# Second sequence prepared before the first maxima, and the opening transfers reordered, in a two-layer cross-attention kernel

## What was changed

All of sequence 1's nine preparation steps move from the opening turn to before it, on TensorE, ScalarE, VectorE and GpSimd alike. SyncE's queue now issues, in this order: the three key parts of sequence 0, the reads of their first half, the queries of sequence 1, the reads of the second half, the rows of ones, the key parts of sequence 1, the context of sequence 2, the stacked queries and keys of sequence 1, and then the mask and the other ones.

```diff
--- before.py
+++ after.py
@@ -488,7 +488,6 @@
         weight_banks = max_ps
 
         SPACED = (1, 4, 7, 10, 14, 22, 26, 30, 34)
-        RAMP_SPACED = tuple(HALF + 3 + 2 * m for m in range(PREP))
 
         class Slots:
 
@@ -522,8 +521,7 @@
 
         def prepared_at(b, s):
 
-            spaced = SPACED if b >= lo else RAMP_SPACED
-            return spaced.index(s) if prepares(b) and s in spaced else None
+            return SPACED.index(s) if prepares(b) and s in SPACED else None
 
         def part_at(b, s, j_first=3):
 
@@ -571,7 +569,7 @@
 
         def prepares(b):
 
-            return stacks(b)
+            return lo <= b and b + 2 < PREPARED
 
         def asks(b):
 
@@ -583,7 +581,7 @@
 
         def stacks(b):
 
-            return b + 2 < PREPARED and (b >= lo or layer == 0)
+            return b + 2 < PREPARED and b >= lo
 
         def of_slot(i):
 
@@ -602,7 +600,7 @@
                     if b + 3 < PREPARED and stacks(b):
                         sp.wait_ge(xs.prep_out, (b + 2) * PREP + 3)
                         xs.load_ctx(sp, A, b + 3)
-                    if b + 2 < hi:
+                    if b + 2 < hi and (b >= lo or layer == 1):
                         xs.stack_q(sp, b + 2)
                     if stacks(b):
                         stack_k(b + 2)
@@ -610,15 +608,19 @@
                 def stack_first_k():
 
                     halves = slice(0, PAIRS // 2), slice(PAIRS // 2, PAIRS)
-                    xs.write_k(sp, 0, k_parts, (0, 1))
-                    xs.await_k_written(sp, 0, (0,))
-                    xs.read_k(sp, 0, halves[0], xs.half_in, (0,))
-                    xs.write_k(sp, 0, k_parts, (2,))
-                    for part in (1, 2):
+                    xs.write_k(sp, 0, k_parts)
+                    for part in WHOLE_K:
                         xs.await_k_written(sp, 0, (part,))
                         xs.read_k(sp, 0, halves[0], xs.half_in, (part,))
+                    xs.write_q(sp, 1)
+                    xs.read_k(sp, 0, halves[1], xs.k_in[0])
                     xs.spread_ones(sp, 0)
-                    xs.read_k(sp, 0, halves[1], xs.k_in[0])
+                    xs.write_k(sp, 1, k_parts)
+                    sp.wait_ge(xs.prep_out, PREP + 3)
+                    xs.load_ctx(sp, A, 2)
+                    xs.read_q(sp, 1)
+                    xs.await_k_written(sp, 1)
+                    xs.read_k(sp, 1, slice(0, PAIRS), xs.k_in[1])
 
                 if layer == 0:
                     first.load_weights(sp, A, 0)
@@ -658,6 +660,7 @@
                     root(0)
                     root(1)
                     low(0)
+                    low(1)
                     pool.wait_ge(bo_scaled, 1)
                     add_bo(0)
                     add_bo(1)
@@ -845,6 +848,8 @@
                         prep(0, m)
                     first.turn_weights(nc, pe, 3, weight_banks)
                     q_product(1)
+                    for m in range(PREP):
+                        prep(1, m)
                     pe.wait_ge(first.made, first.MADE)
                     pe.wait_ge(first.w_out, 4)
                 for b in range(lo - 1, hi):
@@ -938,8 +943,14 @@
                         prep(0, m)
                     first.copy_weights(nc, act, 3, weight_banks)
                     first.gates(nc, act)
+                    for m in range(3):
+                        prep(1, m)
                     xs.read_q(act, 0)
                     act.wait_ge(first.sided, 2)
+                    for m in range(3, PREP):
+                        prep(1, m)
+                        for j in {4: (0,), 5: (1, 2)}.get(m, ()):
+                            middle(1, j)
                 for b in range(lo - 1, hi):
                     turn(b)
                 out_sums(hi - 1)
@@ -1103,6 +1114,8 @@
                     split_q(1)
                     split_q_rest(1)
                     xs.split_q_place(nc, dve, chains["query"], 1)
+                    for j in range(3):
+                        k_less_high(1, j)
                     dve.wait_ge(bo_in, 16)
                     dve.wait_ge(first.tanhed, 1)
                     nc.vector.tensor_scalar(bo[:, :], bo[:, :], tanh_g, None, ALU.mult).then_inc(bo_scaled, 1)
```

## The computation

```python
def _L0_xattn_ref(x1, x2, wq, wk, wv, wo, bo):
    q = (x1 @ wq.T).reshape(b, n, HEADS, HEAD_DIM).transpose(0, 2, 1, 3)
    k = (x2 @ wk.T).reshape(b, m, HEADS, HEAD_DIM).transpose(0, 2, 1, 3)
    v = (x2 @ wv.T).reshape(b, m, HEADS, HEAD_DIM).transpose(0, 2, 1, 3)
    dots = jnp.einsum('bhnd,bhmd->bhnm', q, k) * SCALE
    attn = jax.nn.softmax(dots, axis=-1)
    out = jnp.einsum('bhnm,bhmd->bhnd', attn, v)
    out = out.transpose(0, 2, 1, 3).reshape(b, n, DIM)
    return out @ wo.T + bo
...
x = x + jnp.tanh(g_xattn[0]) * _L0_xattn_ref(_layernorm(x, axis=-1), ctx_1024, ...)
x = x + jnp.tanh(g_ffn[0]) * _L0_ffn_ref(_layernorm(x, axis=-1), ...)
x = x + jnp.tanh(g_xattn[1]) * _L1_xattn_ref(_layernorm(x, axis=-1), ctx_1024, ctx_1024, mask_SxS2_bk0, ...)
x = x + jnp.tanh(g_ffn[1]) * _L1_ffn_ref(_layernorm(x, axis=-1), ...)
```

## The kernel as it stood

| what | before |
|---|---|
| median time | 711.95 us (lowest 711.65) |
| profiled execution: own time / span of its slowest core | 713.12 / 711.4 us |
| PE, DVE, ACT, POOL busy | 86%, 65%, 55%, 20% of the span |
| PE busy in the first ten slices of 17.8 us, in tenths | 5 1 9 9 1 9 9 9 9 9 |
| DMA busy in the same slices, in tenths | 5 9 8 6 9 4 9 1 8 9 |
| granted TensorE clock in the same slices, in tenths | 9 6 8 9 5 9 9 9 9 9 |

### Its profile

How to read it: one execution, slowest core, us unless ns; L and a number is a source line. 1 busy time by engine, 2 the same in 40 slices (tenths; PEclk the granted TensorE clock), 3 DMA queues, 4 the chain that set the end, 5 groups by cost and what they waited for, 6 DMA issues and landing times. The chain is left out here.

```text
span 711.4 us, 14460 instructions; the slowest of 8 cores (701.5 to 711.4 us)
## 1 busy us (share of the span) xinstructions
PE 612.1 (86%) x5125; PEld 372.8 (52%) x5125; DVE 462.9 (65%) x1366; ACT 392.7 (55%) x1005; POOL 139.1 (20%) x197
## 2 busy tenths in 40 slices
PE   5199199999998699999974899999999987996996
PEld 3155055455554366666641355555555545654876
DVE  5398078978785278888886867787777705554122
ACT  3137066767677467777750166665666653863341
POOL 3111000101002067676740011010000005300000
PEclk9689599999999799999985599999999996996999
DMA  5986949189487900000002013915900007000000
GB/s 143 164 115 120 127 95 133 49 140 184 75 149 132 109 1 2 1 2 1 1 2 69 14 55 90 107 22 116 127 3 1 3 1 219 19 2 0 1 1 12
DMA packets 32791, 46.37 MB, mean 65 GB/s; under 512 B 12350, under 2 KB 19654, under 8 KB 32720
## 3 DMA queue, kind: packets, MB, share of 16 engines
q1 hardware_dynamic: 30760, 44.67, 35.5%
q10 hardware_dynamic: 1960, 0.79, 0.7%
HBM read 34.74 MB, written 10.31 MB: 63 GB/s over the span
## 5 line engine op out<-in xcount | busy, mean ns | idle before, releaser
L899 ACT ACTIVATE x_probs<-x_exp_ps 128x400 f32<-128x400 f32 (+1 forms) x384 | 183.9, 505 | 112.5 <-PE x_exp_ps L761 106.1
L733 PE MATMUL x_max_ps<-x_k_st,x_q_st 96*100 96x512 bf16 (+1 forms) x384 | 154.2, 412 | 46.2 <-DMA x_k_st<-x_k_dram 29.8
L965 DVE TENSOR_REDUCE x_max_parts<-x_max_ps 100x1 f32<-100x512 f32 (+1 forms) x192 | 116.0, 653 | 50.1 <-PE x_max_ps L733 47.7
L962 DVE CUSTOM_DVE_ANT_0 x_piece_masked<-x_max_ps,x_mask_q 100x512 bf16<-100x512 f32 (+1 forms) x192 | 118.9, 656 | 39.4 <-PE x_max_ps L733 36.4
L761 PE MATMUL x_exp_ps<-x_q_st,x_k_st 102*128 102x200 bf16 (+1 forms) x768 | 130.3, 252 | 7.4 <-ACT x_probs L899 5.4
L761 PEld LDWEIGHTS x_exp_ps<-x_q_st,x_k_st 102*128 102x128 bf16 (+1 forms) x768 | 70.2, 100 | 65.1 <-ACT x_probs L899 21.4
L733 PEld LDWEIGHTS x_max_ps<-x_k_st,x_q_st 96*100 96x100 bf16 x384 | 49.3, 129 | 97.2 <-issue 25.9
L775 PE MATMUL x_o_ps<-x_probs,x_v 128*18 128x200 f32 x1536 | 84.7, 338 | 1.6 <-ACT x_probs L899 1.6
L757 PE MATMUL x_exp_ps<-x_mask_k,ident_bf 128*128 128x400 bf16 x192 | 65.7, 342 | 3.7 <-ACT x_probs L899 3.7
L646 POOL TENSOR_TENSOR x_k_parts<-x_k_rest,x_k_parts 128x512 bf16<-128x512 f32 (+1 forms) x24 | 26.3, 1100 | 180.1 <-ACT x_k_parts L884 180.1
L1457 ACT ACTIVATE cell_probs<-cell_s_ps,cell_neg_top 100x100 f32<-100x100 f32 x192 | 50.7, 354 | 0.2 <-DVE cell_neg_top L1508 0.2
(11 more groups left out here) (253 smaller groups left out, 941.5 us busy)
## 6 DMA issues: line engine op xcount, KB each, us to landing
x_k_st<-x_k_dram SPq DMA_DIRECT2D x42, 361.0 KB, 12.7
x_k_dram<-x_k_parts SPq DMA_DIRECT2D x24, 361.0 KB, 5.3
x_ctx_raw<-in_ctx SPq DMA_DIRECT2D x8, 704.0 KB
x_k_st<-x_k_dram SPq DMA_DIRECT2D x12, 180.5 KB, 6.5
x_q_st<-x_q_dram SPq DMA_DIRECT2D x42, 50.0 KB, 2.4
moe_w<-in_L_ffn_w SPq DMA_DIRECT2D x1, 2048.0 KB, 10.7
x_q_dram<-x_q_par SPq DMA_DIRECT2D x7, 150.0 KB, 2.2
cell_Wq<-in_L_ffn_Wq SPq DMA_DIRECT2D x1, 384.0 KB
```

The costliest lines, as they stand in the source:

```text
L733: nc.tensor.matmul(max_ps[i % 3][0:S, 0:w], q_st[r][0:SPLIT, h // 2, (h % 2) * S:(h % 2) * S + S], k_st[r][0:SPLIT, h // 2, c0:c0 + w], st ...
L899: nc.scalar.activation(probs[i % (2 * GROUP)][0:k, :], exp_ps[i % 2][0:k, 0:4 * S], ACT.Exp, scale=SCALE).then_inc(xs.exp_out, 1)
L962: nc.vector.tensor_tensor_reduce(piece_masked[:, i % 2, 0:w], piece, mask_q[:, c0:c0 + w], 1.0, LEAST, ALU.add, ALU.max, max_parts[:, h, j ...
L965: nc.vector.tensor_reduce(max_parts[:, h, j:j + 1], piece, AX_X, ALU.max).then_inc(xs.max_out, 1)
```

## Expected

The prediction took the opening to be bound by the keys' way through DRAM. The second wait would shrink from 16 to about 4 us and end 15 us sooner: 712 - 15 = 697 us, range 691 to 703 us.

## Timing with the edit

Faster: a run takes 1.4% less time than it did.

| | before | changed |
|---|---|---|
| median time | 711.8 us | 702.03 us |
| ratio of the times, 95% interval | | 0.9864 [0.984, 0.9888] |
| profiled execution: own time / span of its slowest core | 713.12 / 711.4 us | 701.21 / 699.5 us |
| spans of the eight cores | 701.5 to 711.4 us | 691.8 to 699.5 us |

A forecast was written before the change was run, and what follows sets the result against it.

The forecast's parts named there:

- the early parts: Opening, sequence 1 prepared in the first wait: its key parts are there by about 33 us, not written at 57.
- the landing: Sequence 1's keys arriving after read-back: set by the bytes in the queue, 39 us behind sequence 0's first half.
- the keys land near 72 us: Opening, sequence 1's stacked keys: in place about 39 us after sequence 0's first half, itself there by about 33 us.
- 5.6 MB: Queue behind sequence 0's first half: second half, written parts, context, queries and ones, and 2.17 MB read back; 39 us.
- TensorE would want them at about 68 us: Start of sequence 1's maxima: ramp loses three subtractions of some 0.68 us and begins a little earlier.
- a wait of 4 that was to stay: TensorE before sequence 1's first maximum: the second wait shrinks from 16 to about 4 us.
- in place by 33 us: Opening, first half of sequence 0's keys: estimated landed by about 33 us, with 5.6 MB queued behind it.
- The way to slower: Opening: preparation blocks engines, first maxima slip 10 us, sequence 1's reads land no sooner than 90 us; 716 us, chance 0.03.
- The shorter opening turn: Ramp of the opening: loses three subtractions of some 0.68 us each on VectorE.
- The chances: Whole kernel time: 0.53 faster by over 2%, 0.44 within 2%, 0.03 slower by over 2%.
- a queue at 120 GB/s: Slow case for the opening's transfers, at the low end of 120 to 176 GB/s: gain some 7 to 10 us.

## Review

### Why the prediction was right about the direction and too high in the gain

The prediction said 697 us (691 to 703), a gain of 15; measured were 702.03 us and a gain of 9.8, a ratio of 0.9864 [0.984, 0.9888].

- *The main cause.* TensorE stood 16.0 us for the second sequence's keys, and in the changed kernel it does not stand for them at all on any core. The parts of the keys are written from 33.19 us and not 57.15, and read back from 50.42 us and not 63.96. It takes both halves of the change: the early preparation with the old order of the transfers took as long as before (ratio 0.9993 [0.9947, 1.0039]), because the queue then stood 8.5 to 17.3 us for 0.15 MB of queries to reach DRAM before it issued key parts that had long been made; the new order with the old preparation was slower than before (1.0032 [1.0013, 1.0051]). The forecast laid the early parts to the preparation and the landing to the bytes in the queue; that the queue also waits, in its order, for each round trip through DRAM it did not say. In the kernel before it was so too: the last key part was made at 51.9 us, and the queue, which had stood 10.8 us for the queries, wrote the parts from 57.15.
- *That the keys land near 72 us* held. The six reads are issued from 50.42 to 52.7 us, and the slowest takes 20.1 us from issue to landing; if that is the last one, they are in at about 73 us. The forecast had added up 5.6 MB at an estimated 145 GB/s.
- *That TensorE would want them at about 68 us*, as the maxima would begin a little earlier: this step failed. The first maximum starts at 43.67 us on the slowest core where it was 34.56 on the slowest of before, 9.1 us later, and TensorE comes to the second sequence's keys at 78.3 us, after they have landed. The gain in the opening is then 16.0 less 9.1 plus 2.1 for the shorter opening turn (20.48 to 18.41 us from the first maximum to the first exponential), 9.0 us. The forecast had 15: 16 less a wait of 4 that was to stay, plus 3 for the earlier start.
- *What put it off.* Not the keys of the first sequence, which the forecast had in place by 33 us (the last read of their first half was issued at 27.5 us, and none of the six took over 9.1), but the queries of the first sequence, which it did not count, although TensorE stood 16.4 to 18.6 us for them on four of the eight cores of the kernel before. On the slowest core TensorE was busy with the preparation until 37.7 us and then stood 5.9 us for the queries. The preparation's own end hangs on them too: ScalarE stood 6.7 us, until 30.79, for their write to land and to issue their reads, before it cast the second sequence's keys. They are late by the order of the transfers: with the new order and the old preparation the first maxima started at 37.9 to 45.0 us, after waits of 18.0 to 23.8 us for the queries, and with the early preparation and the old order at 33.7 to 38.0 us, with no such wait over 0.6. Their write and their six reads go through the queue of ScalarE while SyncE's queue now fills the same DMA engines without a gap. With the reads of the keys' second half held until the queries had landed, the first maxima started at 35.3 to 38.8 us and waited for no queries. With the last three steps of the preparation put back behind the start of the maxima, TensorE was free at 26 us on one core and stood 18.2 us for the queries, to 44.24 us. The longest of the six reads took 6.9 us from issue to landing before and 13.4 after, on the slowest cores. The Trainium skill says, in "DMA: Bandwidth & Descriptors", section "Issuing engines are not separate DMA queues", that copies started by several engines run on the same 16 DMA engines and interleave; these runs agree. Why three of the eight cores got the queries 2 to 6 us later than the other five stays open.
- *The way to slower*, that the preparation blocks the engines and the first maxima slip by 10 us, came true in its size (9.1 us) and only in part in its cause: the preparation ended 3.2 us later than the first maximum of before, and the queries made the other 5.9. The keys landed near 73 us and not at 90. Putting the start right alone would not have brought 697 us either: with the second half held, waits of up to 4.4 us for the second keys came back, and the slowest core of a die took 699.5 us, with the edit and without it.
- *The shorter opening turn*, forecast about 2 us shorter without its three subtractions, became 2.1 us shorter, but not by them alone: with only the three value steps put back, which hold none of these subtractions, it took 19.6 to 19.9 us, against 18.2 to 18.4 with all steps moved.
- *The chances* put 0.53 on more than 2%; the change stayed below it, and the range held the time. That is partly luck: a gain of 7 to 10 us was the forecast for a queue at 120 GB/s, and the measured 9.8 us came with keys that landed as forecast and a start that did not.

### What to carry to other kernels

When a long wait is on transfers, follow each of them from the instruction that makes its data to the one that waits for it, the small ones too: here 0.3 MB of queries set the start of the maxima on the slowest cores once the large key transfers filled the DMA engines, although they were on another issuing queue. Here a queue that waited 8.5 to 17.3 us for one round trip through memory held back everything behind it, so issue writes whose data is ready before such a wait, and put between a write and its read back only what is needed first. And where a wait of 16 us vanishes and the time falls by 10, look at the start of the stage in front of it before looking for lost time behind it.

### What the runs showed of the hardware

Eight cores that run the same program on the same chip got the first 0.3 MB of stacked queries, which each of them waited for, and with it their first maximum, at 37.5 to 43.7 us; the metric takes the slowest core. In the profiled execution three cores (3, 4 and 7) were the late ones, and they had the three longest spans (697.1, 699.5 and 699.2 us; the others 691.8 to 695.4).

TensorE's clock stayed at its lower level through the whole run of maxima, though the engine shows as busy. It had stood 5.9 us just before. Windows of the slowest core of the changed kernel (start and end, length, busy us and count of PE, weight loads, DVE, ACT and POOL, granted clock, DMA share, GB/s):

```profile
43.00:61.00 18.00, 16.37 (x33) 4.82 (x33) 16.34 (x34) 0.63 (x2) 0.00 (x0) 0.50 1.00 191
61.00:64.00 3.00, 3.00 (x13) 2.06 (x13) 2.96 (x6) 1.45 (x3) 0.00 (x0) 0.50 1.04 121
64.00:70.00 6.00, 6.00 (x64) 3.76 (x62) 4.24 (x11) 4.56 (x11) 0.55 (x1) 0.94 0.99 116
```

At 0.50 (1.2 GHz) it went through 33 matmuls in 18 us, each behind a reduction of VectorE; with the exponentials' matmuls in between, 64 in 6 us, the granted clock was 0.94.

A short wait can cost more than itself through this clock. Core 3, the 10 us from its first maximum of the second sequence on: with the second half of the first keys held, after a wait of 4.4 us, and then in the changed kernel, without a wait:

```profile
79.13:89.13 10.00, 10.00 (x51) 4.31 (x55) 7.07 (x19) 4.90 (x10) 0.00 (x0) 0.50 0.32 65
75.09:85.09 10.00, 9.05 (x79) 4.64 (x77) 8.51 (x22) 6.46 (x14) 2.14 (x2) 1.00 0.30 67
```

At 0.50 TensorE did 51 matmuls where it did 79 at 1.00, and from that maximum to the end of the first layer's exponentials it took 154.9 us and not 152.0. Here the price did not grow with the wait: behind the 16.0 us of the kernel before the granted clock was 0.76 over the same 10 us, and the stretch took 152.6 us.
